# One core, mixture-of-experts and state-space block: weight loads on SyncE, last W1 row spread by TensorE, group 0 normalised by ScalarE, ranks and halves reordered

**Trace summary.** One profiled execution on the slowest core, in us unless ns is written; L12 is line 12 of the kernel. 1 busy time (PEld: TensorE's weight loads), 2 busy tenths in 40 slices (PEclk: granted clock), 3 DMA queues, 4 the chain that ended last, 5 costly groups with the idle time before them and its releaser, 6 DMA issues.

```text
span 556.0 us, 12976 instructions
## 1 busy us (share of the span) xinstructions
PE 367.9 (66%) x4133; PEld 343.8 (62%) x4133; DVE 421.4 (76%) x1132; ACT 308.5 (55%) x385; POOL 293.6 (53%) x297
## 2 busy tenths in 40 slices
PE   2570008999899994198838986079998999950000
PEld 2570006999889993198737986059998899940000
DVE  5698973888678998955997578828765588983877
ACT  1443907888598884252426814568886888850000
POOL 3257778883077730787000177777700677408770
PEclk9999999999999998599955998579999999995555
DMA  8954813664456641212000011146544567513221
GB/s 295 423 154 114 306 62 101 141 143 124 97 109 145 154 111 48 52 44 53 6 1 2 9 49 53 48 114 143 145 111 106 97 144 153 122 53 118 70 68 48
DMA packets 96878, 60.26 MB, mean 108 GB/s; under 512 B 63280, under 2 KB 87600, under 8 KB 96048
## 3 DMA queue, kind: packets, MB, share of 16 engines
q1 hardware_dynamic: 88048, 36.34, 26.3%
q0 software_dynamic: 8192, 16.79, 11.5%
q10 hardware_dynamic: 576, 6.29, 2.7%
HBM read 18.46 MB, written 28.87 MB: 85 GB/s over the span
## 4 chain that ended last, share of the span: by engine, by line
PE 45%; DVE 17%; POOL 17%; issue 9%; ACT 6%; DMA 5%; ACTq 1%; DVEq 0%; SPq 0%; POOLq 0%
POOL stage L530 10%; PE z_ps L847 7%; PE z_ps L849 7%; PE y_ps L864 7%; PE z_ps L848 7%; PE y_ps L866 6%; POOL slot_x L514 6%; PE y_ps L868 6%; DVE st L1062 2%; ACT hid L653 2%; DMA slot_y<-tile_y 1%; PE z_ps L803 1%; ACT xn L612 1%; DMA stage<-slot_y,slots 1%; DVE halves L1117 1%
## 5 line engine op out<-in xcount | busy, mean ns | idle before, releaser
L530 POOL DMA_INDIRECT stage<-slot_y,slots x128 | 139.5, 1090 | 133.3 <-issue 79.2
L514 POOL DMA_INDIRECT slot_x<-halves,slots x128 | 146.3, 1143 | 106.4 <-DVE halves L1117 68.3
L653 ACT ACTIVATE hid<-z_ps,scales 128x1024 f32<-128x1024 f32 x92 | 102.3, 1112 | 32.2 <-PE z_ps L849 31.6
L1268 DVE SCALAR_TENSOR_TENSOR split_buf<-hid,scales,split_buf 128x1024 f16<-128x1024 f32 x46 | 59.3, 1290 | 31.9 <-ACT split_buf L657 30.5
L1268 DVE SCALAR_TENSOR_TENSOR turned<-hid,scales,turned 128x1024 f16<-128x1024 f32 x46 | 59.3, 1288 | 31.6 <-ACT turned L657 29.4
L864 PE MATMUL y_ps<-W2T,turned 128*128 x368 | 64.3, 219 | 4.4 <-DVE tile_y L1277 2.7
L864 PE MATMUL y_ps<-W2T,split_buf 128*128 x368 | 64.3, 219 | 4.2 <-DVE tile_y L1277 2.7
L868 PE MATMUL y_ps<-W2T,turned 128*128 x368 | 64.0, 219 | 0.0
L866 PE MATMUL y_ps<-W2T,turned 128*128 x368 | 64.0, 219 | 0.0
L868 PE MATMUL y_ps<-W2T,split_buf 128*128 x368 | 64.0, 219 | 0.0
L866 PE MATMUL y_ps<-W2T,split_buf 128*128 x368 | 64.0, 219 | 0.0
(11 more groups left out here) (244 smaller groups left out, 953.7 us busy)
## 6 DMA issues: line engine op xcount, KB each, us to landing
slot_y<-tile_y SPq DMA_DIRECT2D x92, 128.0 KB
slot_x<-tile_y SPq DMA_DIRECT2D x2, 2816.0 KB, 16.6
resid<-in_x SPq DMA_DIRECT2D x8, 256.0 KB, 13.5
stage<-in_W1T ACTq DMA_DIRECT2D x1, 2048.0 KB, 11.5
stage<-in_W2T ACTq DMA_DIRECT2D x1, 2048.0 KB, 20.8
slot_x<-halves,slots POOLq DMA_INDIRECT x128, 2.2
stage<-slot_y,slots POOLq DMA_INDIRECT x128, 2.5
T<-in_W_last ACTq DMA_DIRECT2D x1, 1024.0 KB, 14.3
```

Source lines behind the costliest of these rows:

```text
L514: pool.indirect_dma_start(out=slot_x[g], in_=halves[:, g, j, :], in_offset=None, out_offset=bass.IndirectOffsetOnAxis(ap=slots[:, g, k, j: ...
L530: pool.indirect_dma_start(out=stage[:, g, k, j, :], out_offset=None, in_=slot_y[g], in_offset=bass.IndirectOffsetOnAxis(ap=slots[:, g, k, ...
L653: nc.scalar.activation(hid[:, half], z_ps[half][:, :, :], ACT.Gelu, scale=INV1).then_inc(gelu_done, 1)
L1268: nc.vector.scalar_tensor_tensor(hid_lo[tile.slot], hid[:, half], SH, hid_hi[tile.slot], ALU.mult, ALU.subtract).then_inc(h_ready, 1)
```

**Starting point.**

| what | us |
|---|---|
| median of 3 runs (lowest to highest) | 558.47 (557.06 to 560.02) |
| the profiled execution: its own time | 558.02 |
| its span | 556.0 |
| busy: DVE, PE, ACT, POOL | 421.4, 367.9, 308.5, 293.6 |
| first scatter of run 0 issued | 32.54 |
| first tile matmul of run 0 | 84.15 |
| first scatter of run 2 issued | 316.61 |
| first tile matmul of run 2 | 363.22 |
| last gather issued | 541.75 |
| last add of VectorE starts (then the output is stored) | 552.70 |

**Reference program.**

```python
def ffn(h):                                  # 8 experts, top 2, H = 128, F = 512
    logits = h @ Wr.T + br
    topk_vals, topk_idx = top_k(logits, 2); topk_w = softmax(topk_vals)
    for e in range(8):
        cw = sum(topk_w * (topk_idx == e), -1)
        out += cw[:, None] * (gelu(h @ W1[e].T + b1[e]) @ W2[e].T + b2[e])
    z = out + h
    return layernorm(z, eps=1e-12) * ln_w + ln_b
def mixer(h):                                # D = 128, 16 states
    x1 = h @ w1_w.T + w1_b
    x_ssm = ssm(silu(depthwise_conv3(x1)), sigmoid(A), B, C, D)
    return (x_ssm * silu(h @ v1_w.T + v1_b)) @ w2_w.T + w2_b
x = x + 0.5 * ffn(layernorm(x))              # x is (8, 512, 128)
x = x + mixer(layernorm(x))
x = x + 0.5 * ffn(layernorm(x))
```

**Modification.** All loads are now issued by SyncE, with the row for the sigmoid first, then the tokens, the router, the last W1 row, the zeros, W1, W2, and the second group's tokens. The last W1 row is loaded to one partition only and spread over 128 by eight matmuls with a row of ones; VectorE subtracts each 512-wide part from PSUM. ScalarE normalises all of group 0 and TensorE runs seven matmuls on constants ahead of its first transposes. In the second mixer, ScalarE normalises and halves two quads before the gates, and TensorE counts the ranks before the first convolution. The inverse root takes one step of higher order and one plain step instead of three plain ones, a gathered pick has a semaphore of its own, and in the last run the norm is found after the last two tile results. New semaphores and the order of PSUM banks that follow from this are left out below.

```diff
+            sp.dma_start(ssm_in[:, :], ssm_rows).then_inc(ssm_in_ready, 16)
             for k in range(QUADS):
                 load_x(0, k)
-            sp.dma_start(WrT[:, :], WrT_in).then_inc(small_in, 16)
-            sp.dma_start(ssm_in[:, :], ssm_rows).then_inc(ssm_in_ready, 16)
+            sp.dma_start(WrT[:, :], WrT_in).then_inc(router_in, 16)
             sp.dma_start(br_bc[:, :], br.to_broadcast([P, EXPERTS])).then_inc(small_in, 16)
-            sp.dma_start(same_c[:, :], same_channel).then_inc(ssm_in_ready, 16)
+            for h in range(2):
+                sp.dma_start(last_row[h], W1_last[:, h * W_HALF:(h + 1) * W_HALF]).then_inc(last_in, 16)
...
 
             sp.wait_ge(zeros_ready, 1)
             zero_slots(0)
+            sp.dma_start(w1_in, W1T_in).then_inc(ffn_in, 16)
+            sp.dma_start(w2_in, W2T_in).then_inc(ffn_in, 16)
+            sp.dma_start(same_c[:, :], same_channel).then_inc(same_in, 16)
             for k in range(QUADS):
                 load_x(1, k)
             sp.wait_ge(ssm_const, 1)
...
+            nc.gpsimd.memset(ones[:, :], 1.0).then_inc(ones_ready, 1)
+            settle(nc.gpsimd.memset(ident[:, :], 0.0))
             nc.gpsimd.memset(zero_rows, 0.0).then_inc(zeros_ready, 1)
-            nc.gpsimd.memset(ones[:, :], 1.0)
-            nc.gpsimd.memset(before[:, :], 1.0)
-            settle(nc.gpsimd.memset(ident[:, :], 0.0))
             nc.gpsimd.affine_select(out=ident[:, :], in_=ident[:, :], compare_op=ALU.not_equal, fill=1.0,
                                     base=0, pattern=[[-1, P]], channel_multiplier=1).then_inc(pool_const, 1)
+            settle(nc.gpsimd.memset(before[:, :], 1.0))
             nc.gpsimd.affine_select(out=before[:, :], in_=before[:, :], compare_op=ALU.is_gt, fill=0.0,
...
-            for k in range(QUADS):
-                act.wait_ge(x_in[0][k], 16)
-            act.dma_start(w1_in, W1T_in).then_inc(ffn_in, 16)
-            for h in range(2):
-                act.dma_start(last_row[h], W1_last[:, h * W_HALF:(h + 1) * W_HALF].to_broadcast([P, W_HALF]))\
-                    .then_inc(ffn_in, 16)
-            act.dma_start(w2_in, W2T_in).then_inc(ffn_in, 16)
...
-            act.wait_ge(ssm_in_ready, 32)
+            act.wait_ge(ssm_in_ready, 16)
             nc.scalar.activation(decay[:, 1, :], ssm_in[:, 0:STATES], ACT.Sigmoid).then_inc(decay_in, 1)
             for k in range(QUADS):
                 turn_rows(0, k)
-            apply_norm(("x", 0), 2, 3)
-            split_high(0, 0, 1, 2, 3)
+            for k in range(QUADS):
+                apply_norm(("x", 0), k)
+                split_high(0, k)
...
-            silu_gates(1, 0)
-            silu_gates(1, 1)
-            silu_gates(1, 2)
-            apply_norm(("x", 2), 0)
-            split_high(2, 0)
+            for k in (0, 1):
+                apply_norm(("x", 2), k)
+                split_high(2, k)
+            for k in (0, 1, 2):
+                silu_gates(1, k)
+            apply_norm(("x", 2), 2)
+            split_high(2, 2)
             copy_conv(1, 1)
             silu_gates(1, 3)
-            apply_norm(("x", 2), 1)
-            split_high(2, 1)
-            copy_conv(1, 2)
-            apply_norm(("x", 2), 2)
-            split_high(2, 2)
-            copy_conv(1, 0)
             apply_norm(("x", 2), 3)
             split_high(2, 3)
+            copy_conv(1, 2)
+            copy_conv(1, 0)
             copy_conv(1, 3)
             for k in range(QUADS):
...
+            def warm_up(count):
+
+                for _ in range(count):
+                    nc.tensor.matmul(y_ps[1][:, 0:P], ones[:, :], ones[:, :], start=True, stop=True)
+
+            def spread_last(n):
+
+                key = ("last", 0, n)
+                wait_bank(pe, key)
+                h, at = divmod(512 * n, W_HALF)
+                nc.tensor.matmul(bank(key), ones[0:1, :], last_row[h][:, at:at + 512], start=True, stop=True)\
+                    .then_inc(aux_full, 1)
...
-            pe.wait_ge(pool_const, 2)
-            pe.wait_ge(small_in, 16 * SMALL_LOADS)
-            centre_sums()
+            pe.wait_ge(ones_ready, 1)
+            warm_up(7)
+            pe.wait_ge(pool_const, 1)
             turn_resid(0, 0)
             turn_resid(0, 1)
+            pe.wait_ge(router_in, 16)
+            centre_sums()
+            turn_resid(0, 2)
+            turn_resid(0, 3)
             pe.wait_ge(centred, 1)
-            logits(0, 0)
-            turn_resid(0, 2)
-            logits(0, 1)
-            turn_resid(0, 3)
-            logits(0, 2)
-            logits(0, 3)
+            for k in range(QUADS):
+                logits(0, k)
+            pe.wait_ge(last_in, 16 * 2)
+            for n in range(EARLY_PARTS):
+                spread_last(n)
+            pe.wait_ge(pool_const, 2)
             ranks(0)
+            for n in range(EARLY_PARTS, LAST_PARTS):
+                spread_last(n)
             for k in range(QUADS):
                 turn_resid(1, k)
             for k in range(QUADS):
...
                 gate_product(1, k)
+            ranks(2)
             conv(1, 1)
-            ranks(2)
             gate_product(1, 3)
             for k in (2, 0, 3):
...
-                for _ in range(3):
-                    settle(nc.vector.tensor_tensor(t1[:, at], scale, scale, ALU.mult))
-                    settle(nc.vector.tensor_tensor(t1[:, at], t1[:, at], var[:, at], ALU.mult))
-                    settle(nc.vector.scalar_tensor_tensor(scale, t1[:, at], 1.5, scale, ALU.add, ALU.mult))
+                settle(nc.vector.tensor_tensor(t1[:, at], scale, scale, ALU.mult))
+                settle(nc.vector.tensor_tensor(t1[:, at], t1[:, at], var[:, at], ALU.mult))
+                nc.vector.tensor_scalar(var[:, at], var[:, at], 2.25, None, ALU.mult)
+                settle(nc.vector.scalar_tensor_tensor(t1[:, at], t1[:, at], 5.0 / 3.0, t1[:, at], ALU.add, ALU.mult))
+                settle(nc.vector.scalar_tensor_tensor(scale, t1[:, at], 1.25, scale, ALU.add, ALU.mult))
+                settle(nc.vector.tensor_tensor(t1[:, at], scale, scale, ALU.mult))
+                nc.vector.tensor_scalar(scale, scale, 1.5, None, ALU.mult)
+                settle(nc.vector.tensor_tensor(t1[:, at], t1[:, at], var[:, at], ALU.mult))
+                settle(nc.vector.scalar_tensor_tensor(scale, t1[:, at], 1.5, scale, ALU.add, ALU.mult))
...
-                dve.wait_ge(ffn_in, 16 * 4)
-                for h in range(2):
-                    at = slice(h * W_HALF, (h + 1) * W_HALF)
-                    ins = nc.vector.tensor_tensor(w1_in[0:P - 1, at], w1_in[0:P - 1, at], last_row[h][0:P - 1],
+                dve.wait_ge(ffn_in, 16 * 2)
+                for n in range(LAST_PARTS):
+                    key = ("last", 0, n)
+                    at = slice(512 * n, 512 * n + 512)
+                    wait_unit(dve, key)
+                    ins = nc.vector.tensor_tensor(w1_in[0:P - 1, at], w1_in[0:P - 1, at], bank(key)[0:P - 1],
                                                   ALU.subtract)
-                settle(ins)
-                dve.sem_inc(folded, 1)
+                    freed(ins, key)
+                wait_emptied(dve, key)
...
-                if r % GROUPS == 1:
-                    find_norm(("c", r - 1), LN_EPS_FFN)
+                if r == 1:
+                    find_norm(("c", 0), LN_EPS_FFN)
                 for tile, e in rest:
                     take_result(tile, e)
+                if r == 3:
+                    find_norm(("c", 2), LN_EPS_FFN)
...
-                wait_gathered(dve, g, r // GROUPS + 1, [quad])
+                wait_gathered(dve, g, r // GROUPS + 1, [quad], [k])
...
-            measure(("x", 0), 0, 1)
+            measure(("x", 0), 0, 1, 2)
+            dve.wait_ge(router_in, 16)
+            centre_router()
+            measure(("x", 0), 3)
+            find_norm(("x", 0), LN_EPS_BLOCK)
+            split_ones(0)
             dve.wait_ge(pool_const, 2)
             dve.wait_ge(small_in, 16 * SMALL_LOADS)
-            centre_router()
-            measure(("x", 0), 2, 3)
-            find_norm(("x", 0), LN_EPS_BLOCK)
-            apply_norm(("x", 0), 0, 1)
-            split_ones(0)
             choose(0)
             split_low(0, 0, 1)
             place_slots(0)
```

More of the change, by code:

```diff
@@ L164, in build @@
         w2_in = stage[:, 1].rearrange("p k j d -> p (k j d)")
-        last_row = [a[:, :, :].rearrange("p a b -> p (a b)") for a in (T, U)]
+        last_row = [a[0:1, :, :].rearrange("p a b -> p (a b)") for a in (T, U)]
         W_HALF = EXPERTS * HIDDEN // 2
@@ L206, in build @@
         rest_in = sem("rest_in")
+        router_in = sem("router_in")
+        last_in = sem("last_in")
+        same_in = sem("same_in")
         ffn_in = sem("ffn_in")
         ssm_in_ready = sem("ssm_in_ready")
-        folded = sem("folded")
         pool_const = sem("pool_const")
@@ L212, in build @@
         zeros_ready = sem("zeros_ready")
+        ones_ready = sem("ones_ready")
```

(28 more changed lines are left out.)

**After the run.** Change in run time: -3.5%.

The changed kernel took 538.19 us (median of 4 runs, 536.84 to 539.85) and the kernel before 558.45 us (557.06 to 560.02): the ratio is 0.9645, with a 95% interval of 0.962 to 0.967. The profiled execution took 536.84 us, the fastest of the four, and its span is 534.9 us. So the traces of the two kernels lie 21.2 us apart and the medians 20.3.

The account below looks back on a forecast made before the run. The prediction took two tile passes and three stretches around them to run in sequence, each ended by one chain. Terms of 9.5 + 6 + 1 + 2.5 + 1.5 = 20.5 us gave 538 us, range 532 to 546.

Parts of the forecast that it names:

- the opening: Stretch up to the first tile matmul: earlier scatters and no stall of GpSimd by the fold, together 9.5 us.
- The first scatter starts earlier: Opening: VectorE starts near 15 us and the first scatter near 27, 5.5 us earlier.
- The fold no longer stops GpSimd: Opening: the fold reads PSUM, so its 4.1 us stall of GpSimd was expected to go.
- The chain of VectorE to the second group's owners: Opening: this chain also moves up some 5.5 us and stays just inside.
- The middle: Second mixer up to the scatters of run 2: reordered work 6 us, waiting for single picks 1 us.
- The term for the order: Second mixer: two quads normalised first and ranks before the convolution start run 2's scatters near 310.5 us, for 6 us.
- The term for the single picks: Middle: waiting for single picks gives 1 us at 255 us.
- The fear that owners of the last run would come late: Middle: the forecast held that owners of run 3 (360.1 us) still come in time.
- The end: Last results and collection: later norm of c2 2.5 us, early half quad and shorter root 1.5 us.
- the expected 2.5: End: the norm of c2 moved behind the last two tile results gives 2.5 us.
- The early collection of half the last quad and the shorter root: End: half of the last quad collected early and a shorter root give 1.5 us.
- The forecast's way to a slower time: Opening: weights queued behind the zeros land near 55 us instead of 30, giving 562 us; chance of slower 0.03.

Follow-up runs that it names:

- run 2: Not a follow-up kernel: the first group's scatters, tiles and gathers in the second tile pass; its first scatter starts at 297.88 us, against 316.61 before.
- run 1: Not a follow-up kernel: the second group's tiles and gathers in the first tile pass; from its first gather the middle is counted, 87.89 us against 95.43 before.
- run 3: Not a follow-up kernel: the last run, the second group's in the second tile pass; from its first gather to VectorE's last add 52.38 us, against 52.28 before.

**Why the prediction was right, and where its terms missed.**

The forecast was 538 us, and the measured time is 538.19. The mechanism was right in the opening and in the middle and failed in part at the end. That the total is as close as it is, is luck: terms too small in the opening and the middle and a term too large at the end cancelled, and executions of the same code differ by more than the miss.

**The main cause is the opening, with 11.3 of the 21.2 us between the traces.** The first tile matmul waits for GpSimd's 32 scatters, so it moves with their start and their length; it came at 72.84 us instead of 84.15. The forecast had 9.5 us, in two terms. (These are differences of two traces; the medians lie 20.3 us apart.)

- *The first scatter starts earlier.* Forecast 5.5 us, measured 7.17 (25.37 us against 32.54). ScalarE's queue held the opening: with the loads of W1 and W2 issued by ScalarE again the logits started 2.93 us later and the first scatter 2.98 us later. With the whole opening but the fold put back the first scatter came at 30.79 us and the kernel took 542.49 us, a gain of 15.4 us instead of 20.3. In that run ScalarE issued two transfers ahead of its table load and not four as before, and the load started at 8.61 us and not at 10.45; that answers to the 1.75 us that were still missing to 32.54, though it was not put back alone. The mis-sized term is VectorE's start with the logits, taken at 15 us and measured at 13.94: their 32 matmuls were taken at 7 us, and took 5.73. The stretch from there to the first scatter, taken at 12 us, measured 11.43 us and had been 11.38. The size is partly chance: two other kernels with the same code up to the first scatter had it at 23.96 and 27.36 us, and the second, where the matmuls took 6.83 us, gained 5.2 us, near the forecast.
- *The fold no longer stops GpSimd.* Forecast 4.1 us, measured 3.99 us over the 32 scatters (46.07 to 42.08 us). With the fold reading SBUF again, and no transfer added, two scatters took 2.92 and 1.90 us instead of 0.96 within VectorE's two operations. What such a fold costs is not fixed: in that run the first tile matmul came only 1.31 us later, and the kernel took 540.20 us, a gain 1.4 us smaller.

The chain of VectorE to the second group's owners was forecast to stay just inside, and did: they were written at 72.34 us, and ScalarE's table load for the tiles, at 75.68 us, was released by TensorE.

The Trainium skill, page "SBUF — State Buffer", section "SBUF: two separate sides", says that VectorE and GpSimd arbitrate for one port pair with an exclusive lock, for which a VectorE operation with two SBUF inputs contends only against a GpSimd operation that reads SBUF. The trace agrees that two SBUF inputs of VectorE hold GpSimd up: one scatter took 5.12 us beside two SBUF operands and 0.96 us beside one in PSUM. Which access of the scatter waits, no run here shows.

**The middle gave 8.1 us, forecast 7.** The forecast had the slots of run 2 wait for the second quad's halves, behind gates and a copy on ScalarE, and they did. With the old order put back alone the first scatter of run 2 came 5.56 us later, counted from the first gather of run 1, the second pass 7.1 us later, and the kernel took 544.63 us, a gain of 14.5 us. The term for the order was given as 6 us; in that run it was 5.56 us, and the scatters' own stretch, 1.5 us longer, brought more. The term for the single picks was 1 us; with the picks of a quad awaited together again, the stretch from the first gather of run 1 to the first scatter of run 2 was 1.10 us longer. The fear that owners of the last run would come late was nearly met: ScalarE's wait ended with them at 346.35 us, and TensorE's first tile of that pass came at 343.89, 2.90 us ahead of ScalarE's table load, as before. With the fold from SBUF, and with the loads on ScalarE, the owners came later and the distance was 4.81 and 4.84 us; there the load started 50.55 and 50.60 us behind the first scatter of run 2, against 48.91, so some 1.7 us of the gain was lost in those executions.

**The end gave 1.8 us, forecast 4; this is the step that failed.** It took the last two results to be ready and their stores to be free. The norm of c2 (run 2's results) did move behind them, but the last result then waited 1.60 us for the store of the last tile but two, which used the same half of the buffer, and 1.93 us of the expected 2.5 remained, of which about 0.24 us fits the shorter root. Even that is not sure: in two other kernels with the same end the wait was 3.52 and 3.37 us, and from the result of the last tile but two to the first gather it took 7.46 and 7.31 us, where the kernel before took 7.73 us and the changed one 5.78. The early collection of half the last quad and the shorter root were to give 1.5 us and gave nothing in sum: from the first gather of run 3 to the last add it took 52.38 us, against 52.28 before, though the last root with its norm took 3.01 us instead of 3.26. The moved norm pushed VectorE's scaling and adding of c2 (481.76 to 486.78 us) into the gathers, one of which took 3.39 us; before, the longest took 2.58 us. At the very end the last gather took 1.38 us instead of 0.94, beside an add of VectorE, and its rows landed 3.74 us after its start instead of 2.54, which ate the half quad collected early. With norm and picks put back alone the first gather came 1.70 us later in its pass, the last stretch was 0.53 us shorter, and the kernel took 541.06 us, a gain of 18.0 us. Why the rows landed later was not tested.

The forecast's way to a slower time, the weights landing near 55 us because they stand in one queue behind the zeros, did not come: the fold started at 28.10 us, right behind VectorE's own work.

**What to carry to other kernels.**

Where GpSimd issues a train of indirect transfers on the path, its start moves what follows by nearly as much: with the old opening the first scatter came 5.4 us later and the first tile matmul 4.9 us. Operations of VectorE that read two operands from SBUF beside it can hold a transfer for as long as they last, though not always: the fold cost 4.2 us once and 2.9 us once. Bring one operand to PSUM, if TensorE can put it there, or keep such work out of the train. Keep transfers off the queue of an engine that the first chain needs, and let what releases a long train (here slots and the first halves) go ahead of work that has slack. Before counting a removed wait as gain, look for the next one behind it, such as the reuse of an output buffer (1.60 to 3.52 us here).

**What the runs showed that was not expected.**

- The logits of the opening ran at different rates under the same code. The 32 matmuls took 5.73 us in the changed kernel, 3.64 us in the one with only the middle put back and 6.83 us in the one with only the end put back. The granted clock of TensorE from 8 to 11 us was 0.71 in the first, which mixes its two levels of 1.2 and 2.4 GHz, and 1.00 in the other two. So the rate in the last doesn't follow the record. The first scatter followed, with 25.37, 23.96 and 27.36 us: 3.4 us of spread that no edit made. The window of the kernel with the middle put back (from and to, length, busy time of PE, PEld, DVE, ACT and POOL, then the granted clock, the DMA share and GB/s):

```profile
8.00:11.00 3.00, 3.00 (x30) 3.00 (x28) 2.69 (x17) 1.08 (x2) 1.46 (x5) 1.00 1.05 406
```

The same window of the kernel with the end put back:

```profile
8.00:11.00 3.00, 3.00 (x17) 3.00 (x15) 2.69 (x18) 1.19 (x2) 1.48 (x5) 1.00 1.04 404
```

The Trainium skill, page "TensorE: Matmul & The Clock Gate", "Part 1: The HAM clock gate", warns that clock events in traces have been seen to be unreliable. A record of 1.00 beside matmuls spaced 0.21 us, where 0.11 us was seen under the same record, agrees with it.

- A wide operation of VectorE with two SBUF operands does not stop every scatter. In the changed kernel eight of them, 9.8 us in a row (the splitting of the weights), stretched two scatters to 2.02 us (three with the loads issued by ScalarE) and left the others at 0.96 us, while the two of the fold before held one for 5.12 us.
